# Attention of a four-block network: three buffers of Q and K, loads a group ahead, maxima on nearly every step

### What does this kernel compute?

```python
x = _layernorm(x + _L0_attn_ref(x, ...))   # low-rank q, k, v; 16 heads of 8; softmax over all keys
x = _layernorm(x + _L0_ffn_ref(x, ...))    # gated mixture of expert weights
x = _layernorm(x + _L1_attn_ref(x, ...))   # the same attention, causal
x = _layernorm(x + _L1_ffn_ref(x, ...))    # six layers of windowed attention and ffn
```

```python
scores = jnp.einsum('bhqd,bhkd->bhqk', q, k)            # causal in the second block
attn = jax.nn.softmax(scores / jnp.sqrt(hd), axis=-1)
ctx = jnp.einsum('bhqk,bhkd->bhqd', attn, v)
```

### What does the change do?

Q, K and V have three buffers instead of two. The copy KZ is gone: the maximum matmuls read KS, and rows 48 to 50 of Q are zeroed by a transfer from `norows` with each load until the maxima are stored there. A load is three transfers, one each for Q, K and those rows, in place of twelve, with a semaphore for each buffer. Maximum chunks of a group now begin in the last two steps of the group two before it and go on to the fourth step from the end of the group before it, on every step but one. The weighing matmuls of a step are no longer issued in two halves with a chunk between. The loops run three groups in each pass after a first group outside of them. The diff, cut to its core:

```diff
-    PAIRED = 2
+    PAIRED, BUFS = 2, 3
...
-        QS = sb("QS", [P, 2, GH, SEQ], BF16)
-        KS = sb("KS", [P, 2, GH, SEQ], BF16)
-        KZ = sb("KZ", [P, 2, GH, SEQ], BF16)
-        V = [sb(f"V{i}", [P, TPB, GH, 32]) for i in range(2)]
+        QS = sb("QS", [P, BUFS, GH, SEQ], BF16)
+        KS = sb("KS", [P, BUFS, GH, SEQ], BF16)
+        norows = sb("norows", [3, GH, SEQ], BF16)
+        V = [sb(f"V{i}", [P, TPB, GH, 32]) for i in range(BUFS)]
...
-        room = [CH - c0 for _, _, c0 in steps[:NS - 3]]
+        turn_steps = [NS - 2, NS - 1, *range(NS - 2)]
+        room = [CH - steps[s][2] for s in turn_steps[:NS - 1]]
         need = [width + 64 for *_, width in chunks]
-        first_chunk, done, k = [0], 0, 0
-        for s in range(NS - 3):
-            while k < NC and (done + need[k] / 2) * sum(room) <= sum(need) * sum(room[:s + 1]):
+        share, done, k = {}, 0, 0
+        for i, s in enumerate(turn_steps):
+            first = k
+            while k < NC and i < NS - 1 and (done + need[k] / 2) * sum(room) <= sum(need) * sum(room[:i + 1]):
                 done += need[k]
                 k += 1
-            first_chunk.append(k if s < NS - 4 else NC)
-        first_chunk += [NC] * 3
-
+            share[s] = range(first, k if i != NS - 2 else NC)
...
-                sp.wait_ge(zeroed, 5 + FIRST)
+                sp.wait_ge(zeroed, 4 + FIRST)
                 qg = q_parts.rearrange("(g h d) j t -> g (d j) h t", h=GH, d=HD)
                 kg = k_parts.rearrange("(g h d) j t -> g (d j) h t", h=GH, d=HD)
 
-                def load(g, par):
-                    for h in range(GH):
-                        sp.dma_start(QS[0:KROWS, par, h, :], qg[g, :, h, :]).then_inc(operands, 16)
-                        sp.dma_start(KZ[0:KROWS, par, h, :], kg[g, :, h, :]).then_inc(operands, 16)
-                        sp.dma_start(KS[0:KROWS, par, h, :], kg[g, :, h, :]).then_inc(operands, 16)
-
-                load(0, 0)
-                load(1, 1)
-                for g in range(2, GROUPS + 1):
-                    sp.wait_ge(scores, 2 * NS * (g - 1) + FIRST)
-                    load(g % GROUPS, g % 2)
+                def load(g, b):
+                    sp.dma_start(QS[0:KROWS, b, :, :], qg[g, :, :, :]).then_inc(operands[b], 16)
+                    sp.dma_start(KS[0:KROWS, b, :, :], kg[g, :, :, :]).then_inc(operands[b], 16)
+                    sp.dma_start(QS[KROWS:KROWS + 3, b, :, :], norows[:, :, :]).then_inc(operands[b], 16)
+
+                for g in range(BUFS):
+                    load(g, g)
+                for g in range(BUFS, GROUPS + 1):
+                    sp.wait_ge(scores, 2 * NS * (g - BUFS + 1) + FIRST)
+                    load(g % GROUPS, g % BUFS)
...
-                nc.vector.memset(KZ[:, :, :, :], 0.0).then_inc(zeroed, 1)
+                nc.vector.memset(norows[:, :, :], 0.0)
...
-                def max_chunk(k, par):
+                def max_chunk(k, b):
                     h, qt, kc, width = chunks[k]
                     bank = at["chunk", k] % 3
                     diag = causal and kc * CH + width == (qt + 1) * P
-                    mm = nc.tensor.matmul(p_r[:, bank, 0:width], QS[:, par, h, qt * P:(qt + 1) * P],
-                                          KZ[:, par, h, kc * CH:kc * CH + width], start=True, stop=True)
+                    mm = nc.tensor.matmul(p_r[:, bank, 0:width], QS[:, b, h, qt * P:(qt + 1) * P],
+                                          KS[:, b, h, kc * CH:kc * CH + width], start=True, stop=True)
...
-                def weigh(s, g, par, part, parts):
+                        score(0, g + 1, (b + 1) % BUFS, pair)
+
+                def weigh(s, b):
                     hq, kt, c0 = steps[s]
-                    width = (CH - c0) // parts
-                    cols = slice(c0 + part * width, c0 + (part + 1) * width)
                     for h in range(GH):
-                        mm = nc.tensor.matmul(p_o[32 * h:32 * h + 32, cols], V[par][:, kt, h, :],
-                                              probs[:, s % 2, h, cols], start=kt == 0 and part == 0, stop=s in ends,
+                        mm = nc.tensor.matmul(p_o[32 * h:32 * h + 32, c0:CH], V[b][:, kt, h, :],
+                                              probs[:, s % 2, h, c0:CH], start=kt == 0, stop=s in ends,
                                               skip_group_check=True)
-                    if part == parts - 1:
-                        mm.then_inc(weighted, 1)
+                    mm.then_inc(weighted, 1)
...
+                def step(s, g, b, v, vb, loads):
+                    hq, kt, c0 = steps[s]
+                    todo = list(share[s])
+                    pe.wait_ge(exped, g * (2 * NS) + (2 * s + 1) + FIRST)
+                    if s == NS - 2:
+                        pe.wait_ge(operands[vb], loads * 48)
+                    if s == NS - 1:
+                        pe.wait_ge(m_stored, (g + 2) * 48)
+                    for k in todo[0:2]:
+                        bank_free(("chunk", k), v)
+                    next_score(s, g, b, 0)
+                    for k in todo[0:2]:
+                        max_chunk(k, vb)
+                    pe.wait_ge(exped, g * (2 * NS) + 2 * s + 2 + FIRST)
+                    if s == 0:
+                        pe.wait_ge(v_ready, g + (BUFS + 1) + FIRST)
+                    if kt == 0:
+                        pe.wait_ge(o_kept, g * 2 + hq + FIRST)
+                    for k in todo[2:3]:
+                        bank_free(("chunk", k), v)
+                    next_score(s, g, b, 1)
+                    for k in todo[2:3]:
+                        max_chunk(k, vb)
+                    weigh(s, b)
+                    for k in todo[3:]:
+                        bank_free(("chunk", k), v)
+                        max_chunk(k, vb)
+                    if s == 1:
+                        turn_out(g * 2 - 1, 0, g)
+                    if s == ends[0] + 1:
+                        turn_out(g * 2, 1, g)
+                    if s == NS - 3:
+                        turn_maxima(v + 1)
...
+                pe.wait_ge(operands[0], 48)
...
+                pe.wait_ge(operands[1], 48)
+                for s in (NS - 2, NS - 1):
+                    for k in share[s]:
+                        bank_free(("chunk", k), 0)
+                        max_chunk(k, 1)
...
+                with nc.Fori(0, (GROUPS - 1) // BUFS, engines=bass.OrderedEngineSet([pe.engine]),
+                             hint_back_edge=True) as i:
+                    for b in range(BUFS):
+                        v = i * BUFS + (b + 1)
+                        for s in turn_steps:
+                            if s >= NS - 2:
+                                step(s, v - 1, b, v, (b + 2) % BUFS, i + (1 + (b + 2) // BUFS))
+                            else:
+                                step(s, v, (b + 1) % BUFS, v, (b + 2) % BUFS, None)
```

More of the change, by code:

```diff
@@ L273, in attention @@
         ends = [s for s in range(NS) if s == NS - 1 or steps[s + 1][0] != steps[s][0]]
-        room = [CH - c0 for _, _, c0 in steps[:NS - 3]]
+        turn_steps = [NS - 2, NS - 1, *range(NS - 2)]
+        room = [CH - steps[s][2] for s in turn_steps[:NS - 1]]
         need = [width + 64 for *_, width in chunks]
-        first_chunk, done, k = [0], 0, 0
-        for s in range(NS - 3):
-            while k < NC and (done + need[k] / 2) * sum(room) <= sum(need) * sum(room[:s + 1]):
+        share, done, k = {}, 0, 0
+        for i, s in enumerate(turn_steps):
+            first = k
+            while k < NC and i < NS - 1 and (done + need[k] / 2) * sum(room) <= sum(need) * sum(room[:i + 1]):
                 done += need[k]
                 k += 1
-            first_chunk.append(k if s < NS - 4 else NC)
-        first_chunk += [NC] * 3
+            share[s] = range(first, k if i != NS - 2 else NC)
         ring = []
-        for s in range(NS):
-            ring += [("chunk", k) for k in range(first_chunk[s], first_chunk[s + 1])]
+        for s in turn_steps:
+            ring += [("chunk", k) for k in share[s]]
             if s == 1:
@@ L302, in rows_bank @@
             return p_r[0:GH * TPB, at["rows", 0] % 3, 0:P]
-        operands, consts, m_stored = sem("operands", 0), sem("consts", 0), sem("m_stored", 0)
+        operands = [sem(f"operands{b}", 0) for b in range(BUFS)]
+        consts, m_stored = sem("consts", 0), sem("m_stored", 0)
         maxima, max_read = sem("maxima"), sem("max_read")
@@ L332, in _, with copy @@
+                for g in range(BUFS):
[3 more added lines that the diff above has]
+                    load(g % GROUPS, g % BUFS)
             @block.gpsimd
             def _(pool):
-                def copy(g, par):
+                def copy(g, b):
                     src = vals[:, ds(g // 4 * TPB, TPB), ds(g % 4 * GH, GH), :]
-                    nc.gpsimd.tensor_copy(V[par][:, :, :, 0:HD + 1], src).then_inc(v_ready, 1)
```

(128 more changed lines are left out.)

### What does the profiler show before the change?

The page is one execution under the profiler, slowest core; times in us unless marked ns, Lnnn a source line. Parts: engine busy times, 40 slices in busy tenths (PEclk is TensorE's granted clock), DMA queues, the critical chain, the costliest instruction groups (busy, mean ns, idle before and its releaser), DMA issues. The chain is left out here.

```text
span 7318.7 us, 234028 instructions
## 1 busy us (share of the span) xinstructions
PE 5469.4 (75%) x97763; PEld 3236.4 (44%) x98062; DVE 4598.2 (63%) x9701; ACT 3348.4 (46%) x6819; POOL 2639.3 (36%) x2351
## 2 busy tenths in 40 slices
PE   5887887445777746888888888888888888888874
PEld 1222222112333314555555555555555555555552
DVE  5666665345545445666766666666666666676664
ACT  1444444221333314555555555555555555555542
POOL 0000000000000005555555555555555555555550
PEclk9999998577988857888888888888888888888885
DMA  3011100002111100001100110011001100110000
GB/s 95 14 20 20 20 15 13 26 14 77 20 26 20 26 36 18 24 23 30 34 22 24 29 32 23 23 31 29 23 23 32 29 23 23 32 29 23 23 19 18
DMA packets 99954, 197.63 MB, mean 27 GB/s; under 512 B 23616, under 2 KB 50048, under 8 KB 99328
## 3 DMA queue, kind: packets, MB, share of 16 engines
q1 hardware_dynamic: 94944, 195.44, 10.4%
q10 hardware_dynamic: 4896, 0.84, 0.1%
HBM read 67.45 MB, written 27.26 MB: 13 GB/s over the span
## 5 line engine op out<-in xcount | busy, mean ns | idle before, releaser
L366 DVE TENSOR_REDUCE a_mpart<-a_pr 128x1 f32<-128x512 f32 (+2 forms) x1904 | 1110.5, 629 | 737.1 <-PE a_pr L443 407.4
L592 ACT ACTIVATE a_probs<-a_ps 128x1024 f32<-128x1024 f32 (+3 forms) x896 | 802.8, 933 | 1083.4 <-PE a_ps L461 603.4
L1295 ACT ACTIVATE w_probs<-w_pa,w_nm,w_rqs 128x64 f32<-128x64 f32 x3072 | 971.2, 415 | 125.7 <-DVE w_nm L1443 124.2
L1288 ACT ACTIVATE w_sq<-w_pr 128x512 f32<-128x512 f32 x768 | 466.2, 607 | 898.8 <-DVE w_sinb L1431 898.8
L461 PE MATMUL a_ps<-a_QS,a_KS 128*128 128x512 bf16 (+3 forms) x1688 | 517.1, 391 | 418.5 <-DMA a_KS<-k_parts 177.7
L443 PE MATMUL a_pr<-a_KZ,a_QS 128*128 128x512 bf16 (+3 forms) x1813 | 615.7, 376 | 113.6 <-DMA a_KS<-k_parts 88.5
L1217 PE MATMUL w_pr<-w_xc,w_w 128*128 128x256 f32 (+1 forms) x1152 | 461.1, 581 | 291.3 <-issue 291.3
L336 POOL COPY a_V<-a_vals 128x288 f32 (+1 forms) x32 | 14.4, 455 | 1768.6 <-PE a_po L481 1768.5
L1005 POOL TENSOR_TENSOR w_sinb<-w_sinb,w_tabk 128x512 f32<-128x512 f32 x384 | 489.1, 1274 | 283.8 <-DVE w_sinb L1431 283.8
L1031 POOL TENSOR_TENSOR w_probs<-w_probs,w_rden 128x512 f32<-128x512 f32 x384 | 393.1, 1045 | 541.1 <-DVE w_rden L1453 541.1
L1431 DVE STREAM_SHUFFLE w_sinb<-w_pr 128x512 f32<-128x512 f32 x768 | 562.1, 732 | 0.0
(11 more groups left out here) (222 smaller groups left out, 9966.6 us busy)
## 6 DMA issues: line engine op xcount, KB each, us to landing
w_Vp<-w_V SPq DMA_DIRECT2D x192, 384.0 KB, 3.6
w_Vp<-w_V SPq DMA_DIRECT2D x192, 128.0 KB, 3.4
a_QS<-q_parts SPq DMA_DIRECT2D x136, 96.0 KB, 3.5
a_KZ<-k_parts SPq DMA_DIRECT2D x136, 96.0 KB, 3.7
a_KS<-k_parts SPq DMA_DIRECT2D x136, 96.0 KB, 3.8
q_parts<-a1p_part SPq DMA_DIRECT2D x48, 128.0 KB, 1.8
k_parts<-a1p_part SPq DMA_DIRECT2D x48, 128.0 KB, 1.8
q_parts<-a2p_part SPq DMA_DIRECT2D x48, 128.0 KB, 1.8
```

What stands on the lines that cost most here:

```text
L366: nc.vector.reduce_max(mpart[:, h, qt, kc:kc + 1], p_r[:, at["chunk", k] % 3, 0:width], AX_X).then_inc(max_read, 1)
L592: nc.scalar.activation(probs[:, s % 2, 2 * pair:2 * pair + 2, c0:CH], p_s[:, pair, :, c0:CH], ACT.Exp, scale=SM_SCALE).then_inc(exped, 1)
L1288: nc.scalar.square(sq[:, u, :, :], UNIT_BANK[u][:, :, :]).then_inc(S[f"sq{u}"], 1)
L1295: op = nc.scalar.activation(probs[:, g, t, c, :], s_of(g)[:, t, c, :], ACT.Exp, bias=nm[:, g, t, c:c + 1], scale=scale_of(g)[:, t, c:c + 1])
```

### What were the times without the change?

| what | value |
|---|---|
| median of three runs | 7322.6 us |
| profiled execution, own time / span | 7320.54 us / 7318.7 us |
| first attention stage (full), about | 97 to 1220 us of the span |
| second attention stage (causal), about | 1690 to 2600 us of the span |
| busy over the span: TensorE / VectorE / ScalarE / GpSimd | 5469.4 / 4598.2 / 3348.4 / 2639.3 us |
| mean granted TensorE clock, of full speed | 0.851 |
| transfers of QS, KZ, KS from DRAM, each stage and all | 136 each over both stages, 96.0 KB each |

### Faster or slower?

Change in run time: -3.6%.

| kernel | median of its runs | ratio to the kernel before, 95% interval |
|---|---|---|
| before | 7319.86 us | 1 |
| changed | 7051.0 us (7049.76 to 7052.99) | 0.9636 (0.9624 to 0.9648) |

What follows compares the result with a forecast made beforehand. The prediction took TensorE to be held up at each group's start until the next Q and K land. Savings of 177.8 + 30 + 20 + 10 = 238 us gave 7085 us, range 7025 to 7160.

Steps and rivals of the forecast that it cites:

- The waits of 85.5 and 92.3 us go altogether: Step 0 of each group, both attention stages: TensorE's waits for the next Q and K vanish with earlier transfers, 177.8 us.
- 30 us from the first step after each wait: Step 0 after a wait takes 5.5 us against 3.39 in mid group; 1 us back for each of 30 waits.
- 20 us ahead of the first matmul: Start of each attention stage: first maximum matmul waits for three transfers, not 24, despite more clearing; 10 us saved a stage.
- 10 us from the order of the maxima: Mid-group steps: 64 chunks spread over 15 steps instead of 13, while TensorE's own work fills most of a step; 10 us.
- The way to slower: whole weighing starves VectorE between chunks: Attention steps: one exposed reduction, 0.64 us a step, adds 287 us, giving 7412 us; slower by over 2%: chance 0.02.
- The wait for ScalarE at the end of a group stays: Group's end: TensorE's wait for ScalarE, most of 77.9 us, stays because the ring still ends with the transposed maxima.

### Why the prediction held, and which of its terms were mis-sized

The main cause of the measured gain is that TensorE no longer stands still at the start of each group for the next group's Q and K: 177.8 us of waits over both attention stages are gone, of 269 us saved (7319.9 us before, 7051.0 us after; 265 us against the 7316.3 us that the kernel before took beside the experiments). The time fell inside the forecast range and close to the 7085 us that it named. But three of the four terms of the sum were wrong in size: two came out some 17 and 12 us too large and one 54 us too small, so that the closeness is in part luck.

- *The waits of 85.5 and 92.3 us go altogether.* They did. The forecast laid this to the early start; the runs divide it. With the new form of the load alone (three transfers in place of twelve, no second copy of K, with the third buffers and the new loops), still issued late, the kernel took 7236.6 us and 114.9 us of waits were left. With the same transfers issued a group earlier it took 7114.8 us and none was left. So the form is worth 62.9 us of the waits and the early start 114.9. Whether fewer transfers or a third fewer bytes did the former was not separated. The Trainium skill, page "DMA: Bandwidth & Descriptors", section "Rules for kernel authors", advises to issue a DMA early and to wait on its semaphore late, and to coalesce many small transfers into one large one. The trace agrees with the first at 114.9 us; for the second it shows at most 62.9 us here, with the bytes down by a third as well.
- *30 us from the first step after each wait.* Only some 13 us came. The forecast had read one such step, 5.5 us against 3.4 us in mid group (another group's took 4.95 us), and counted 1 us of the difference as given back. The after-effect of the wait is real: in the kernel before, TensorE's granted clock was 0.50 of full speed right behind a wait of 6.19 us, and two score matmuls took 1.06 us there; with early loads and everything else in the old order it was 1.00, they took 0.60 us, and the step took 4.2 us. What the forecast did not see is a wait that the wait for K had covered. ScalarE copies out the previous group's result between two exponentials of that step; with early loads TensorE waits 0.90 us for it, and its waits for ScalarE grew from 77.9 to 92.0 us in the full stage and from 80.7 to 94.8 us in the causal one. Inside the groups, new form and early start together saved 71.0 + 120.2 = 191.2 us by the rows that finish the maxima, 13 us more than the waits themselves.
- *20 us ahead of the first matmul.* Some 8 us came: the first maxima were finished 3.7 us earlier in the full stage, and in the causal stage 4.5 us earlier, counted from the last maxima of the full stage. From the issue of the first transfer to the first matmul the full stage needs 8.2 us instead of 17.2, 9.0 less. But three buffers of K must be cleared and their lower rows set to -1 first, and that last fill went from 6.9 to 10.3 us, so that the first transfer was issued at 119.5 us instead of 114.3, 5.2 later. The Trainium skill, page "VectorE: DVE Perf Modes", section "Zero memsets can be issued as uint32 (trn2)", says that a fill of zero can go at four bytes per element. The trace agrees: Q's two buffers of zeros took 3.5 us before, the fill of as many elements per partition of K with -1 took 6.9.
- *10 us from the order of the maxima.* This was the largest miss: the new order is worth 63.8 us (7114.8 us with early loads and the old order, 7051.0 with all). The forecast held that TensorE's own work fills most of a step of 3.4 us anyway, so that fewer chunks in it would help little. It did not see that the same change shortens that work. With four chunks instead of five, a full-stage step no longer needs a chunk between two halves of the weighing, and the step falls to 2.92 us; with the halves it is 3.08. In the causal stage the spread gave nearly all of the gain by itself: 23.5 us of 25.4 came with the weighing still in halves. The two steps that now take chunks pay for part of it: from the first score after the group's maxima to step 0 the changed kernel needs 8.8 us (691.42 to 700.24 us of its timeline), the one with early loads and the old order 5.9 us (590.59 to 596.47). Still the full stage's group falls from 60.1 to 57.8 us and the causal stage's from 45.5 to 43.9.
- *The way to slower: whole weighing starves VectorE between chunks.* The mechanism is real in the full stage, though far smaller than the 287 us that it was priced at. With whole weighing on the old 13 steps of mostly five chunks the kernel was 36.1 us slower than with halves (7150.9 against 7114.8 us): the full stage's step takes 3.79 us instead of 3.39, and TensorE waits 0.57 us in it for a PSUM bank. The causal stage was 4.1 us faster with whole weighing. On the new steps whole weighing is 32.3 us faster than halves (7051.0 against 7083.3 us), 25.4 us of it inside the groups. So undividing pays only with the spread; the spread pays either way, 31.5 us with halves.
- *The wait for ScalarE at the end of a group stays.* It did, 77.9 us before and 73.2 us after in the full stage, since the maxima of a group are still transposed, split and stored right ahead of the exponentials that follow.

What stays open: 9.7 us of the 270.8 us between the two profiled spans lie behind the last maxima of the causal stage, 8.2 of them behind the last copy of a result, in code that the change doesn't touch. The time from those maxima to the end was 4734.0 us before, 4724.3 us after, and 4725 to 4731 us with other parts of the change undone; no run was made on it. The seven runs of the kernel before that were timed beside the experiments spread over 13 us themselves (7313.2 to 7326.3 us), so that it need not be an effect of the change.

### What carries over to other kernels?

What a wait for a load costs, where the load is issued only when its buffer comes free, is read from the row of that wait. Here a leaner load took a third of the 177.8 us away, and starting it a group earlier, into a third buffer, took the rest. What a long step after such a wait gives back should be read from what else that step holds, as another wait can stand behind the first. In a loop that passes chunks through a ring of banks, count the chunks of a step against the banks. Here four chunks instead of five on most steps made a shorter order of the other work possible, which on steps of five chunks had cost 36.1 us: tried alone, that edit would have looked like a loss.

### What did the runs show of the hardware that was not expected?

After the 4.4 us in which TensorE waits for ScalarE at a group's end, it runs at half clock. In the kernel before it did so behind a wait of 6.19 us for K too (granted clock 0.50 from 775 to 780 us). Stretches of 5 us of the changed kernel (busy time by engine, then granted clock, DMA share, GB/s):

```profile
690.00:695.00 5.00, 3.58 (x11) 1.09 (x15) 1.66 (x3) 3.76 (x4) 0.00 (x0) 0.50 0.02 3
695.00:700.00 5.00, 4.51 (x25) 0.89 (x18) 3.36 (x6) 1.97 (x4) 0.44 (x1) 0.92 0.94 159
700.00:705.00 5.00, 4.76 (x27) 1.48 (x31) 4.39 (x8) 3.94 (x5) 0.01 (x1) 1.00 0.02 3
```

The granted 0.50 is 1.2 of 2.4 GHz, and two score matmuls that take 0.59 us at full clock take 1.03 us there. The change put chunks of the maxima into just these steps, and the spread paid all the same (31.5 us with the weighing in halves).

With late loads in the new form (three transfers), the transfers' bulk was over well before TensorE was released. Stretches of 4 us of that kernel, in the same columns:

```profile
616.00:620.00 4.00, 2.22 (x24) 0.73 (x20) 0.00 (x0) 2.54 (x3) 0.45 (x1) 1.00 1.07 173
620.00:624.00 4.00, 1.52 (x5) 0.75 (x7) 0.75 (x2) 1.02 (x1) 0.00 (x0) 0.85 0.06 9
```

The DMA share falls from 1.07 to 0.06 at about 620 us (in stretches of 1 us it is 1.09 from 619 on, 0.24 from 620 and 0.01 from 621), and TensorE starts at 622.48. The profile puts the wait down to the small transfer that zeroes three rows of Q, the last of the three; no run was made without it.
